# A token router's slot list: scattered to DRAM from each sequence's step, in place of one-hot tables after the last

**Trace summary.** The page is one execution under the profiler, slowest core; times in us unless marked ns, Lnnn a source line. Parts: engine busy times, 40 slices in busy tenths (PEclk is TensorE's granted clock), DMA queues, the critical chain, the costliest instruction groups (busy, mean ns, idle before and its releaser), DMA issues. The chain is left out here.

```text
span 1038.6 us, 27509 instructions
## 1 busy us (share of the span) xinstructions
PE 959.1 (92%) x7576; PEld 828.6 (80%) x7640; DVE 642.3 (62%) x1661; ACT 541.6 (52%) x1389; POOL 472.5 (45%) x678
## 2 busy tenths in 40 slices
PE   3999999999999999999933999999999999999996
PEld 2999999998888988999822777777777777777775
DVE  2666678989988888766577444444444444444443
ACT  1666666887878878866511433333333333333332
POOL 3333333666656555633134344444444444444442
PEclk9999999999999999999955999999999999999999
DMA  3335530000000000000000122222222222222222
GB/s 115 129 102 196 181 129 16 25 27 14 24 15 23 25 13 26 17 24 25 22 16 16 29 41 41 41 40 41 41 41 41 41 41 41 41 41 41 41 41 26
DMA packets 28956, 49.02 MB, mean 47 GB/s; under 512 B 5136, under 2 KB 23312, under 8 KB 27888
## 3 DMA queue, kind: packets, MB, share of 16 engines
q0 software_dynamic: 15680, 20.80, 12.9%
q1 hardware_dynamic: 13232, 27.68, 7.5%
HBM read 30.60 MB, written 17.86 MB: 47 GB/s over the span
## 5 line engine op out<-in xcount | busy, mean ns | idle before, releaser
L723 PE MATMUL bank<-gu_all,region 128*128 x1704 | 267.4, 314 | 1.2 <-ACT region L879 0.8
L723 PEld LDWEIGHTS bank<-gu_all,region 128*128 128x128 f16 x1704 | 165.4, 98 | 87.4 <-issue 4.5
L531 POOL DMA_INDIRECT out_hidden<-region,row_idx x71 | 113.7, 1601 | 160.5 <-DVE region L1214 159.7
L1193 DVE SCALAR_TENSOR_TENSOR region<-bank,up_gain,region 128x352 f32<-128x352 f32 x142 | 82.8, 584 | 151.1 <-ACT region L889 151.1
L889 ACT ACTIVATE region<-bank,gate_gain 128x352 f32<-128x352 f32 x142 | 78.8, 555 | 181.7 <-PE bank L723 176.4
L780 ACT ACTIVATE region<-bank,region 128x128 f32<-128x128 f32 x512 | 145.8, 384 | 23.9 <-DVE region L940 21.8
L744 PE MATMUL bank<-down_all,region 128*128 (+1 forms) x1278 | 151.5, 272 | 1.4 <-DVE region L1201 1.4
L569 PEld LDWEIGHTS bank<-region 128*128 128x128 f32 x1024 | 136.8, 194 | 7.8
L569 PE MATMUL bank<-region 128*128 128x128 f32 x1024 | 137.3, 278 | 3.4
L744 PEld LDWEIGHTS bank<-down_all,region 128*128 128x128 f16 (+1 forms) x1278 | 121.5, 97 | 15.6 <-issue 1.6
L590 PEld LDWEIGHTS bank<-region 128*128 128x128 f32 x1024 | 129.8, 192 | 4.1 <-ACT region L801 0.9
(11 more groups left out here) (174 smaller groups left out, 1470.7 us busy)
## 6 DMA issues: line engine op xcount, KB each, us to landing
gu_all<-in_gate_up SPq DMA_DIRECT2D x8, 1408.0 KB, 7.1
down_all<-in_down SPq DMA_DIRECT2D x8, 768.0 KB, 8.2
normed_tokens<-x_row SPq DMA_DIRECT2D x32, 129.0 KB, 2.3
out_hidden<-hidden SPq DMA_DIRECT2D x32, 128.0 KB, 2.1
region<-normed_tokens,tok_idx POOLq DMA_INDIRECT x71
out_hidden<-region,row_idx POOLq DMA_INDIRECT x71, 3.9
region<-in_emb,gathered_idx POOLq DMA_INDIRECT x64, 2.5
wqk_s<-in_wq SPq DMA_DIRECT2D x1, 256.0 KB, 3.0
```

Source lines behind the costliest of these rows:

```text
L531: eng.indirect_dma_start(out=out, out_offset=bass.IndirectOffsetOnAxis(ap=row_idx[:, at.u:at.u + 1], axis=0), in_=y_s[:, at.u, :], in_offs ...
L723: mm = eng.matmul(bank[2 * half + g][:, 0:HALF], xe_t[:, at.u, (x_part * KC + c) * P:(x_part * KC + c + 1) * P], gu_parts[:, e, c, half, w ...
L1193: eng.scalar_tensor_tensor(out=h_s[:, half, :], in0=bank[2 * half + 1][:, 0:HALF], scalar=up_gain[:, bass.ds(at.i, 1)], in1=silu[:, half, ...
```

**Starting point.**

- time, median of 3 (lowest to highest): 1043.5 us (1041.92 to 1046.57)
- the profiled execution: its time, its span: 1040.34 us, 1038.6 us
- granted TensorE clock, mean: 0.97
- busy in the span: TensorE matmul, VectorE, ScalarE, GpSimd: 92%, 62%, 52%, 45%
- scatter of a tile's result, issue to landing, median: 3.9 us
- store of a sequence's normed tokens, issue to landing, median: 2.3 us

**Computes.**

```python
h = 0.5 * (weight[(x * 31 + 7) % 16384] @ proj + weight[(x * 131 + 13) % 16384] @ proj)   # (32, 128, 256)
h = h + attention(layernorm(h))                       # 16 heads of 16, causal, inner layernorm, residual
t = layernorm(h).reshape(4096, 256)
top_w, top_idx = top_k(softmax(t @ router_w.T), 2)
w_te = einsum('tk,tke->te', top_w, one_hot(top_idx, 8))
g, u = einsum('th,eih->tei', t, gate_w), einsum('th,eih->tei', t, up_w)      # inner size 704
h = h + einsum('tei,ehi,te->th', silu(g) * u, down_w, w_te).reshape(32, 128, 256)
```

**Patch.** A sequence's step now also computes its pairs' slots. Every expert has a fixed region of 4096 entries in a list in DRAM, and an entry is a token number and a weight. GpSimd scatters the step's 256 entries with two indirect DMAs. The tables and the stage that decodes them are gone. After the last sequence SyncE loads the list of each tile with a DMA of its own, from an address that VectorE has computed, 71 in all. At the start the list is filled with entries that point at spare rows with weight zero, and spare rows are added to the normed tokens, which are 256 words each now.

```diff
+LISTED = 12 * TOKENS
-    xs = nc.dram_tensor("normed_tokens", (TOKENS, XW), F32).ap()
+    xs = nc.dram_tensor("normed_tokens", (TOKENS + P, D), F32).ap()
+    listed = nc.dram_tensor("listed_pairs", (LISTED, 2), I32).ap()
 # SyncE
-            eng.wait_ge(zero_sb, 1)
+            eng.wait_ge(zero_sb, 3)
             eng.dma_start(out[TOKENS:TOKENS + P, :], scaled[:, 0:D]).then_inc(zero_out, 16)
+            eng.dma_start(xs[TOKENS:TOKENS + P, :], scaled[:, 0:D]).then_inc(zero_out, 16)
+            eng.dma_start(listed.rearrange("(p a) w -> p (a w)", p=P), no_pairs).then_inc(zero_out, 16)
...
+            eng.wait_ge(slot_sb, 1)
+            for u in range(2):
+                eng.wait_ge(pair_out[u], 32 * (SEQS // 2))
+            def list_tile(t):
+                base = eng.value_load(base_of[0:1, t:t + 1], min_val=0, max_val=LISTED - P)
+                return eng.dma_start(listed_s[:, t, :], listed[bass.ds(base, P), :])
+            for t in range(2):
+                list_tile(t).then_inc(list_first, 16)
+            for t in range(2, TILES):
+                list_tile(t).then_inc(list_rest, 16)
 # GpSimd
+            def list_pairs(at):
+                waits_apart(eng, (zero_out, 48), (sl_sb, at.i + 1), (c_w, at.i + 1), (pair_tok, at.i + 1))
+                for c in range(2):
+                    eng.indirect_dma_start(
+                        out=listed, out_offset=bass.IndirectOffsetOnAxis(ap=slot_i[:, at.u, c:c + 1], axis=0),
+                        in_=pair[:, at.u, c, :].bitcast(I32), in_offset=None,
+                    ).then_inc(pair_out[at.u], 16)
...
                     eng.tensor_tensor(rF[:, :], aF[:, :], minus_half[:, :], ALU.pow).then_inc(f_pow, 1)
+                if chosen is not None:
+                    list_pairs(chosen)
-            weigh(0, 0)
-            weigh(1, 1)
-            with eng.Fori(1, PAIRS // GROUP // 2) as k:
-                weigh(2 * k, 0)
-                weigh(2 * k + 1, 1)
-            eng.wait_ge(tok_sb, 1)
+            eng.wait_ge(list_first, 32)
...
             fetch(At(0, 0))
             fetch(At(0, 1))
-            eng.wait_ge(row_sb, 1)
+            eng.wait_ge(list_rest, 16 * (TILES - 2))
 # TensorE, in a sequence's step
+                if chosen is not None:
+                    eng.wait_ge(both_sb, chosen.i + 1)
+                    wait(eng, counted, chosen.i)
+                    wait(eng, sl_all, chosen.i)
+                    wait(eng, attn_sb, mid.i if mid is not None else SEQS)
+                    eng.matmul(AV[:, RANKS], before[:, :], both_h[:, :], start=True, stop=False)
+                    eng.matmul(AV[:, RANKS], onesb[:, :], cum_h[:, chosen.i, :], start=False, stop=True).then_inc(rank_ps, 1)
 # TensorE, after the sequences
-            eng.matmul(bank[0][:, 0:NE], before[:, :], bh, start=True, stop=False)
-            eng.matmul(bank[0][:, 0:NE], onesb[:, :], cum_h[:, 0:SEQS, :].rearrange("p a b -> p (a b)"), start=False, stop=True).then_inc(rank_ps, 1)
-            eng.matmul(bank[1][:, 0:EXPERTS], onesb[:, :], cum_h[:, SEQS, :], start=True, stop=True).then_inc(rank_ps, 1)
-            fill(0, 0, first=True)
-            fill(0, 1)
-            with eng.Fori(1, groups // 2 - 1) as k:
-                fill(k, 0)
-                fill(k, 1)
-            fill(groups // 2 - 1, 0)
-            fill(groups // 2 - 1, 1, last=True)
+            eng.matmul(bank[1][:, 0:EXPERTS], onesb[:, :], cum_h[:, SEQS, :], start=True, stop=True).then_inc(total_ps, 1)
 # VectorE, in a sequence's step
+                if chosen is not None:
+                    eng.wait_ge(rank_ps, chosen.i + 1)
+                    eng.tensor_tensor(chosen_slot[:, :, :], chosen_mask[:, :, :],
+                                      AV[:, RANKS].unsqueeze(1).to_broadcast([P, 2, EXPERTS]), ALU.mult).then_inc(sl_all, 1)
...
+                    eng.tensor_reduce(slot_i[:, chosen.u, :], chosen_slot[:, :, :], AX, ALU.max).then_inc(sl_sb, 1)
 # VectorE, after the sequences
-            onehots(0, 0)
-            onehots(1, 1)
-            with eng.Fori(1, PAIRS // GROUP // 2) as k:
-                onehots(2 * k, 0)
-                onehots(2 * k + 1, 1)
...
+            by_tile(base_t, bounds, steps_b)
+            eng.scalar_tensor_tensor(out=base_of[:, :], in0=iota_tile[0:1, :], scalar=float(P), in1=base_t[0:1, :], op0=ALU.mult,
+                                     op1=ALU.add).then_inc(slot_sb, 1)
...
+            eng.wait_ge(list_first, 32)
+            eng.wait_ge(list_rest, 16 * (TILES - 2))
             for half in range(2):
                 eng.memset(bank[4 + half][CHUNKS[2]:P, 2 * P:3 * P], 0.0).then_inc(h_clear, 1)
-            def slot_weight(at):
...
-                eng.tensor_scalar(y_s[:, at.u, :], bank[6][:, 0:D], slot_w[:, bass.ds(at.i, 1)], None,
-                                  ALU.mult).then_inc(y_sb, 1)
+                eng.tensor_scalar(y_s[:, at.u, :], bank[6][:, 0:D], weight_of[:, bass.ds(at.i, 1)], gain2[:, bass.ds(at.i, 1)],
+                                  ALU.mult, ALU.mult).then_inc(y_sb, 1)
```

More of the change, by code:

```diff
@@ L114, in build @@
         onesb = sb("onesb", [P, P], BF16)
-        iota_lo = sb("iota_lo", [P, P])
         iota_tile = sb("iota_tile", [P, TILES])
-        trash_row = sb("trash_row", [P, 1])
-        iota_pair = sb("iota_pair", [P, PAIRS])
-        place1 = sb("place1", [P, 1])
+        first_slot = sb("first_slot", [P, EXPERTS])
         iota_expert = sb("iota_expert", [P, EXPERTS])
@@ L141, in build @@
         scaled = sb("scaled", [P, 2 * UNIT + DOWN_UNIT])
-        count_lo = scaled[:, D:D + P].bitcast(I32)
+        no_pairs = scaled[:, 2 * UNIT:2 * UNIT + 2 * LISTED // P].bitcast(I32)
         count_place = scaled[:, D + P:D + P + 1].bitcast(I32)
@@ L193, in build @@
         x2 = sb("x2", [P, 2, D])
-        x_row = sb("x_row", [P, 2 * XW])
+        x_row = sb("x_row", [P, 2 * D])
         x_out = x_row[:, :].rearrange("p (u n) -> p u n", u=2)
@@ L214, in build @@
         used[0] = 0
[L215 to L218, removed]
         ends, ends2, starts = part(EXPERTS), part(EXPERTS), part(EXPERTS)
-        cmp_f = part(TILES, EXPERTS)
+        past = part(TILES, EXPERTS - 1)
+        bounds, steps_b = part(EXPERTS), part(EXPERTS - 1)
+        base_t = part(TILES)
         exp_f = part(TILES)
@@ L228, in build @@
         count_i, tiles_i = part(EXPERTS, dt=I32), part(EXPERTS, dt=I32)
[L229 to L238, removed]
-        cum_h = sb("cum_h", [P, SEQS + 1, EXPERTS], BF16)
[L241 to L246, removed]
+        chosen_mask = sb("chosen_mask", [P, 2, EXPERTS])
+        chosen_slot = sb("chosen_slot", [P, 2, EXPERTS])
+        slot_i = sb("slot_i", [P, 2, 2], I32)
+        pair = sb("pair", [P, 2, 2, 2])
+        pair_token = pair[:, :, :, 0].bitcast(I32)
+        both_h = sb("both_h", [P, EXPERTS], BF16)
+        cum_h = sb("cum_h", [P, SEQS + 1, EXPERTS], BF16)
+        listed_s = sb("listed_s", [P, TILES, 2], I32)
+        token_of = listed_s[:, :, 0]
+        weight_of = listed_s[:, :, :].bitcast(F32)[:, :, 1]
+        base_of = sb("base_of", [1, TILES], I32)
         exp_of = sb("exp_of", [1, TILES], I32)
@@ L256, in build @@
         row_idx = sb("row_idx", [P, 2], I32)
-        xe_all = part(2 * XW)
+        xe_all = part(2 * D)
         xe = xe_all.rearrange("p (u n) -> p u n", u=2)
@@ L294, in build @@
         zero_sb, zero_out = sem("zero_sb"), sem("zero_out")
-        route, rank_ps = sem("route"), sem("rank_ps")
-        oh_lo, oh_hi, oh_hp, oh_hc, tab_mm = (
-            sem(n) for n in ("oh_lo", "oh_hi", "oh_hp", "oh_hc", "tab_mm"))
+        route, rank_ps, total_ps = sem("route"), sem("rank_ps"), sem("total_ps")
+        sl_all, sl_sb, pair_tok = sem("sl_all"), sem("sl_sb"), sem("pair_tok")
+        pair_out = [sem("pair_out0"), sem("pair_out1")]
+        list_first, list_rest = sem("list_first"), sem("list_rest")
         m_sb, both_sb, counted = sem("m_sb"), sem("both_sb"), sem("counted")
-        tile_sb, tok_sb, row_sb, gain_sb = sem("exp_of_sb"), sem("tok_sb"), sem("row_sb"), sem("gain_sb")
+        tile_sb, slot_sb, gain_sb = sem("exp_of_sb"), sem("slot_sb"), sem("gain_sb")
         tidx, ridx = sem("tidx"), sem("ridx")
@@ L312, in build @@
         AV, FB, VB, OB = bank[4], bank[5], bank[6], bank[7]
+        RANKS = slice(400, 400 + EXPERTS)
         N_ATT = 16 * 9
@@ L419, in _ @@
             eng.memset(minus_half[:, :], -0.5).then_inc(const_p, 1)
-            eng.iota(row_of[:, :], pattern=[[1, TILES]], base=0, channel_multiplier=0).then_inc(const_p, 1)
-            eng.iota(count_lo, pattern=[[1, P]], base=0, channel_multiplier=0).then_inc(const_p, 1)
+            eng.iota(token_of, pattern=[[1, TILES]], base=0, channel_multiplier=0).then_inc(const_p, 1)
+            eng.iota(no_pairs.rearrange("p (b a w) -> p b a w", a=P, w=2), pattern=[[0, LISTED // P // P], [1, P], [0, 2]], base=TOKENS,
+                     channel_multiplier=0).then_inc(const_p, 1)
```

(117 more changed lines are left out.)

53 lines of the change are left out of this document (removed).

**After the run.** Change in run time: +6.2%.

The changed kernel took 1109.25 us in the median of four runs (1105.24 to 1110.23), against 1043.7 us before (1041.92 to 1046.57, four runs). That is 1.062 times the time, 95% interval 1.058 to 1.065: about 65 us slower. The profiled execution took 1105.24 us, the quickest of the four.

What follows compares the result with a forecast made beforehand. TensorE was taken to bound the sequence and tile stages, with the gap between them on the path. Gap 14, narrow matmuls 5, start 1, minus 3 gave about 17 us slower: 1060 us, range 1042 to 1080.

Steps and rivals of the forecast that it cites:

- the list's transfers: Between sequences and tiles: SyncE's 71 list loads at 0.6 us each take 43 us, first expert matmul near 581.
- The sequence stage: Every sequence: two narrow matmuls add 5 us over 32 sequences; GpSimd's 2.7 us of scatters fit into 3.8 us idle.
- The narrow matmuls: Every sequence, on saturated TensorE: two narrow matmuls cost 0.15 us together or somewhat more, 5 us over 32 sequences.
- Behind the last sequence: After the last choice's weight at 527.8 us: two scatters and their 3.9 us landing, list complete at about 535.
- The start and the tile loop: Larger fill and list initialization cost about 1 us at the start; the tile loop stays at TensorE's pace.
- The gap before the tiles: From the last sequence to the first expert matmul: tables removed, list loads added, 14 us later than before.
- the allowance: In the sum: minus 3 us because SyncE's issues may be nearer than 0.6 us.
- The rival: List issues every 0.33 us, expert matmuls 4 us earlier, narrow matmuls hidden in TensorE's gaps: 1038 us; faster had chance 0.12.

**Why the prediction was wrong.**

The forecast was 1060 us, range 1042 to 1080, slower with 0.80. The direction was right; the measured 1109.25 us lies far outside, because two terms of the sum were mis-sized.

- **The main cause, the list's transfers.** The step that failed: two neighbouring issues of SyncE stood 0.59 us apart, so 71 list transfers at 0.6 us would take 43 us and be on the path. That they are serial and on the path was right. One took 1.11 us and all of them 78 us; the first expert matmul started at 630.7 us, against 567.0 before and 581 forecast. The two stores from which I took 0.59 us have addresses that come from loop counters. A list transfer first reads its address from SBUF and works on it before it can be issued. With fixed addresses the same 71 transfers took 0.48 us each and the kernel 1065.4 us. Shared by SyncE and ScalarE, the 71 took about 40 us and the kernel 1070.5 us. With one transfer of the same 9088 entries the kernel took 1033.5 us, against 1043.7 before and 1109.25 with the change. Between the last sequence and the first expert matmul the stretch fell from 97.0 to 26.1 us. The 71 issues, one after the other, therefore cost about 71 us there, and the medians of the two kernels lie 76 us apart. Both the kernel with fixed addresses and the one with a single transfer leave out where a tile's entries really begin, so they price the issues and are no working versions. The 43 us of the forecast for 71 issues missed the measured 78 by 35 us.
- **The sequence stage.** I expected 5 us from the two narrow matmuls that count places in each sequence's step, on a saturated TensorE, and that GpSimd's two scatters would fit into 3.8 us of idle time before the power of the output norm. The 32 sequences took 486.3 us from the first to the last, 11.4 more than the 474.9 before. The 3.8 us came from one step of the stretch in which GpSimd also splits the experts' weights and the step is longer; it is the longest such idle time there. In an ordinary step the idle time was 1.44 us, and 2.7 us of scatters don't fit. That is the premise that failed. VectorE then waited 15.3 us in total for that power, in 19 steps, where before it had waited 0.3 us once. With the scatters alone left out the stage was back at 475.3 us. The wait isn't the loss by itself: with only the narrow matmuls left out it was still 15.7 us, and the stage took 477.4.
- **The narrow matmuls.** The 0.15 us for the two of a sequence was right for ordinary steps: 14.96 us against 14.82. But with them alone left out the stage got 8.9 us shorter and not 4.5, as the cost of the matmuls and that of the scatters don't add. Part of what they share is the granted clock, which fell to 1.2 GHz behind TensorE's gaps five times between 200 and 420 us, against three before. Three further kernels with the same sequence stage as the changed one took 484.0, 489.3 and 490.1 us for it, with four, six and seven falls. So some 2 us go with each fall, and by that two more falls are about 4 of the 11.4 us (an estimate). How scatters and matmuls lead to more falls, and what the rest of their joint cost is, stays open.
- **Behind the last sequence.** I put 7 us between the last weight and the list's completion, with 3.9 us for the landing of a scatter. SyncE began to read the first address 7.9 us after the last weight, and a scatter landed after 4.2 us.
- **The start and the tile loop.** 1 us and nothing were expected; 1.0 and 1.2 us more were measured.
- **The sum.** I had also taken off 3 us in case issues were nearer than 0.6 us. The gap before the tiles missed by 37 us, the stage by 6, and the allowance and the tile loop by 4: together the 48 us between the forecast 17 and the measured 65.
- **The rival.** The other side of the forecast was an issue every 0.33 us, first expert matmuls 4 us earlier than before and 1038 us. (A gain of 4 us, with the 1 us for the start, gives about 1040 us from 1043.5, not 1038.) It has the duration of the issue right and leaves out what stands ahead of it. With one list transfer from a fixed address in place of the 71, the first expert matmul started at 558.6 us, 8.4 earlier than before, and the kernel took 1033.5 us. Its narrow matmuls didn't hide in TensorE's gaps, as the rival had them: an ordinary step was 14.96 us there too.

**What to carry to other kernels.**

Price a loop of small transfers by the instruction stream that issues them: the time between starts with everything that each one needs, an address read from memory above all, times their number, and ask who waits for the last. Many small transfers whose data is trivial can hold a kernel up while the DMA engines idle. Here 71 of them took 78 us. Sharing them between two engines halved that, and one transfer of as many rows from a fixed address landed after 7 us. What was not run: to let the expert matmuls start after the first transfers and wait for the others tile by tile. By these traces a tile takes 6.7 us (472.8 us for 71) and a transfer 1.11 us, so the transfers could keep ahead; that is an estimate. Before work is put into an engine's idle time, take the smallest idle time over the kinds of steps that the loop has, not that of one step; here that was 1.44 us in ordinary steps and 3.8 us in the one that was read.

**What the runs showed of the hardware.**

- A transfer whose address is read from SBUF cost SyncE 1.11 us, one with a fixed address 0.48 us back to back. The issue alone is shown as 0.33 us in the first case and 0.43 us in the second. The read of the address is shown as 0.27 us.
- 9088 rows of 8 bytes landed 7.0 us after one issue; 128 such rows took 1.7 us.
- A gap of TensorE of 1.65 us in an otherwise full stage was followed by a stretch at 1.2 GHz in some steps (clock 0.83 over 10 us) and by none in others of the same program. Kernels with the same sequence stage had four to seven such falls, and the stage took 484.0 to 490.1 us.
